# A recurrence in halves of rows: both halves in the same order, half a pair apart

## The diff under test

On VectorE the halves take the same order of operations, the second half a pair later: products, the rank left over from the other half, sums, the other half's new state, the first rank. On TensorE `add_terms` moves ahead of `add_rank` in both halves, and `add_outers` of the second half to behind the first half's rank. GpSimd adds outer products of two steps only in the first half of a span (pairs 1 and 3 of eight) in place of four pairs of eight. The reciprocal and the dot sums on VectorE move one pair earlier.

```diff
--- before.py
+++ after.py
@@ -1774,9 +1774,9 @@
         OPS = 10
         READY = 8
         SUMMED = (1, 3)
-        SUMMED_HALVES = (0, 1)
+        SUMMED_HALVES = (0,)
         AHEAD = READY + 2 + len(SUMMED_HALVES)
-        L1, A0, D1, R0, A1, K0, R1, L0, K1, D0 = range(1, OPS + 1)
+        A0, L1, R0, D1, K0, A1, L0, R1, D0, K1 = range(1, OPS + 1)
         BEHIND = 5
 
 
@@ -2018,24 +2018,24 @@
             def products(g, m, pair, h, up=1):
                 q = g * PAIRS + pair
                 old = state[:, (m * PAIRS + pair - 1) % RING, :].rearrange("p (i j) -> p i j", j=D)
-                dve.wait_ge(chain, CHAIN + 1 + (q * OPS + D1 if h else (q - 1) * OPS + D0))
+                dve.wait_ge(chain, CHAIN + 1 + max(0, q * OPS + D1 if h else (q - 1) * OPS + D0))
                 dve.tensor_tensor(prod[:, h].rearrange("p v (i j) -> p v i j", j=D),
                                   old[:, rows[h], :].unsqueeze(1).broadcast_to(three_halves),
                                   three[g % 2][:, pair, :, :].unsqueeze(2).broadcast_to(three_halves),
                                   ALU.mult).then_inc(chain, up)
 
-            def sums_of(g, m, pair, h):
+            def sums_of(g, m, pair, h, up=1):
                 dve.wait_ge(chain, CHAIN + 1 + (g * PAIRS + pair) * OPS + (A1 if h else A0))
                 dve.tensor_reduce(u[:, pair, :, rows[h]],
                                   prod[:, h, 0:2].rearrange("p s (i j) -> p s i j", j=D),
-                                  AX.X, ALU.add).then_inc(chain, 1)
-
-            def rank_one(g, m, pair, h, step):
+                                  AX.X, ALU.add).then_inc(chain, up)
+
+            def rank_one(g, m, pair, h, step, up=1):
                 dve.wait_ge(chain, CHAIN + 1 + (g * PAIRS + pair) * OPS + (R1 if h else R0))
                 dve.tensor_tensor(rank[:, step, part_of[h]].rearrange("p (i j) -> p i j", j=D),
                                   u[:, pair, step, rows[h]].unsqueeze(2).broadcast_to(half_square),
                                   vectors(m, step, FB)[:, pair, :].unsqueeze(1).broadcast_to(half_square),
-                                  ALU.mult).then_inc(chain, 1)
+                                  ALU.mult).then_inc(chain, up)
 
             def new_state(g, m, pair, h, up=1):
                 q = g * PAIRS + pair
@@ -2058,21 +2058,25 @@
                         dve.wait_ge(pre, 1 + g * AHEAD + READY)
                         dve.wait_ge(firsts_copied, 1 + g + 1)
                     if last:
+                        products(g, m, pair, 0)
                         rank_one(*last, 1, 1)
-                    if last:
-                        products(g, m, pair, 0)
+                        sums_of(g, m, pair, 0)
                         new_state(*last, 1)
                     else:
-                        products(g, m, pair, 0, D1)
-                    sums_of(g, m, pair, 0)
+                        products(g, m, pair, 0, L1)
+                        sums_of(g, m, pair, 0, D1 - L1)
+                    rank_one(g, m, pair, 0, 0)
                     products(g, m, pair, 1)
-                    rank_one(g, m, pair, 0, 0)
+                    rank_one(g, m, pair, 0, 1)
                     sums_of(g, m, pair, 1)
-                    rank_one(g, m, pair, 0, 1)
+                    if pair % 2 == 0:
+
+                        dve.wait_ge(copied, COPIED + g * COPIES + pair // 2 - 1)
+                    new_state(g, m, pair, 0)
                     rank_one(g, m, pair, 1, 0)
-                    if pair == 2 and g >= 4:
+                    if pair == 1 and g >= 4:
                         invert(g - 4)
-                    if pair == 3 and ahead:
+                    if pair == 2 and ahead:
                         sum_dots(*ahead)
                     if pair == PAIRS - 1:
                         dve.wait_ge(dots_made, 1 + g + 1)
@@ -2080,14 +2084,10 @@
                         dve.tensor_tensor(from_u[m % 4][:], u[:, :, 0, :],
                                           dots[m % 4][:, :, 1, 0:1].broadcast_to([P, PAIRS, D]), ALU.mult)\
                            .then_inc(from_u_made, 1)
-                    if pair % 2 == 0:
-
-                        dve.wait_ge(copied, COPIED + g * COPIES + pair // 2 - 1)
-                    new_state(g, m, pair, 0)
 
             spans(part)
             end = before(NSPANS, 0, 0, 0)
-            rank_one(*end, 1, 1)
+            rank_one(*end, 1, 1, L1)
             new_state(*end, 1, D1 - L1)
 
             dve.wait_ge(chain, CHAIN + 1 + NSPANS * PAIRS * OPS + D1)
@@ -2192,7 +2192,7 @@
                     pe.wait_ge(pre, 1 + g * AHEAD + READY + of_halves[n // (PAIRS // 2)])
 
                 q = g * PAIRS + n
-                pe.wait_ge(chain, CHAIN + 1 + (q * OPS + D1 if h else (q - 1) * OPS + D0))
+                pe.wait_ge(chain, CHAIN + 1 + max(0, q * OPS + D1 if h else (q - 1) * OPS + D0))
                 summed = n // (PAIRS // 2) in SUMMED_HALVES and n % (PAIRS // 2) in SUMMED
                 for s in range(1 if summed else 2):
                     pe.matmul(added[h][:, 0:HALF], ident[:],
@@ -2228,19 +2228,19 @@
             def part(*at):
                 ahead, behind = there(*at, 1), there(*at, -2)
                 for n in range(PAIRS):
-                    add_outers(*at, n, 1)
                     add_decayed(at[0], n, 0)
-                    add_rank(at[0], n, 0)
                     if behind:
                         add_terms(*behind, 2 * n)
+                    add_rank(at[0], n, 0)
+                    add_outers(*at, n, 1)
                     add_decayed(at[0], n, 1)
+                    if behind:
+                        add_terms(*behind, 2 * n + 1)
                     add_rank(at[0], n, 1)
                     if n + 1 < PAIRS:
                         add_outers(*at, n + 1, 0)
                     elif ahead:
                         add_outers(*ahead, 0, 0)
-                    if behind:
-                        add_terms(*behind, 2 * n + 1)
 
             spans(part)
             for g in range(NSPANS - 2, NSPANS):
```

## The computation

```python
def step(S, xs):
    r_t, w_t, k_t, v_t, a_t, b_t = xs
    sa = jnp.einsum('bhij,bhj->bhi', S, a_t)
    S = S * jnp.exp(w_t)[:, :, None, :] + sa[..., None] * b_t[:, :, None, :] + v_t[..., None] * k_t[:, :, None, :]
    o_t = jnp.einsum('bhij,bhj->bhi', S, r_t)
    return (S, o_t)
_, o = jax.lax.scan(step, S0, xs)      # 1024 steps
```

## The kernel as it stood

| | |
|---|---|
| time, median of 3 runs | 4228.82 us (4225.24 to 4230.47) |
| the profiled execution | 4263.54 us, span 4261.8 us |
| PE busy | 3772.3 us (89%) |
| DVE (VectorE) busy | 3103.4 us (73%) |
| ACT (ScalarE) busy | 2311.4 us (54%) |
| POOL (GpSimd) busy | 2100.2 us (49%) |

### One profiled run, no edit

One profiled execution on the slowest core, in us unless ns is written; L12 is line 12 of the kernel. 1 busy time (PEld: TensorE's weight loads), 2 busy tenths in 40 slices (PEclk: granted clock), 3 DMA queues, 4 the chain that ended last, 5 costly groups with the idle time before them and its releaser, 6 DMA issues. The chain is left out here.

```text
span 4261.8 us, 69860 instructions
## 1 busy us (share of the span) xinstructions
PE 3772.3 (89%) x22244; PEld 2610.1 (61%) x22244; DVE 3103.4 (73%) x8550; ACT 2311.4 (54%) x7477; POOL 2100.2 (49%) x1867
## 2 busy tenths in 40 slices
PE   5999999999997689699959999999999999957698
PEld 2344444444443656466637888888888888847465
DVE  4778778778773501289959999999999999958210
ACT  1666666666665511277623666666666666623211
POOL 2212212212211522133349999999999999803322
PEclk7999999999998589799979999999999999977799
DMA  4323323323243524145452323332323232168142
GB/s 114 81 73 84 85 75 82 84 76 83 74 107 91 187 92 134 48 184 208 176 153 32 43 37 44 36 45 36 44 36 45 36 44 36 23 185 268 55 135 79
DMA packets 466732, 378.00 MB, mean 89 GB/s; under 512 B 298861, under 2 KB 424586, under 8 KB 460229
## 3 DMA queue, kind: packets, MB, share of 16 engines
q1 hardware_dynamic: 454084, 348.38, 33.4%
q0 software_dynamic: 12288, 25.28, 1.8%
HBM read 221.61 MB, written 159.58 MB: 89 GB/s over the span
## 5 line engine op out<-in xcount | busy, mean ns | idle before, releaser
L750 DVE TENSOR_REDUCE at_neg_max<-at_slot 128x1 f32<-128x512 f32 (+3 forms) x1216 | 745.4, 654 | 247.6 <-PE at_slot L542 244.7
L672 ACT ACTIVATE at_prob<-at_slot 128x512 f32<-128x512 f32 (+1 forms) x1216 | 631.4, 577 | 354.5 <-PE at_slot L562 353.5
L2218 PE MATMUL sc_ps_o<-sc_terms,sc_ident 128*128 128x256 f32 x2048 | 608.3, 381 | 2.0 <-DVE sc_o_buf L2004 2.0
L2198 PE MATMUL sc_added<-sc_outer,sc_ident 128*128 128x128 f32 x3072 | 543.0, 286 | 67.1 <-POOL sc_outer L1919 47.4
L390 POOL TENSOR_SCALAR_AFFINE_SELECT at_prob<-at_prob 128x512 f32<-128x512 f32 x256 | 163.2, 638 | 887.5 <-ACT at_prob L672 887.3
L2110 ACT ACTIVATE sc_seen<-sc_state 128x512 f32<-128x512 f32 x256 | 269.6, 1053 | 540.7 <-DVE sc_prod L2022 535.5
L2022 DVE TENSOR_TENSOR sc_prod<-sc_state,sc_three 128x384 f32<-128x384 f32 x1024 | 559.3, 546 | 3.7 <-POOL sc_from_v L1904 3.7
L2198 PEld LDWEIGHTS sc_added<-sc_outer,sc_ident 128*128 128x128 f32 x3072 | 442.0, 191 | 155.2 <-issue 74.5
L2035 DVE TENSOR_TENSOR sc_rank<-sc_u,sc_pack 128x128 f32<-128x128 f32 x2048 | 529.6, 279 | 0.4
L2207 PE MATMUL sc_added<-sc_rank,sc_ident 128*128 128x128 f32 x2048 | 449.9, 301 | 69.2 <-DVE sc_rank L2035 68.5
L1934 POOL TENSOR_TENSOR sc_terms<-sc_seen,sc_pack 128x1024 f32<-128x1024 f32 (+2 forms) x288 | 491.7, 1743 | 0.0
(11 more groups left out here) (309 smaller groups left out, 6840.8 us busy)
## 6 DMA issues: line engine op xcount, KB each, us to landing
packed<-pr_pack SPq DMA_DIRECT2D x16, 3072.0 KB
sc_pack<-packed SPq DMA_DIRECT2D x512, 96.0 KB, 3.7
parts<-at_parts SPq DMA_DIRECT2D x96, 256.0 KB
f_up_w<-in_ffn_wi SPq DMA_DIRECT2D x16, 1024.0 KB
f_down_w<-in_ffn_wo SPq DMA_DIRECT2D x16, 1024.0 KB
at_q_stack<-parts SPq DMA_DIRECT2D x32, 384.0 KB
at_k_stack<-parts SPq DMA_DIRECT2D x32, 384.0 KB
slots<-at_no_row SPq DMA_DIRECT2D x2, 4128.0 KB
```

Source lines behind the costliest of these rows:

```text
L672: act.activation(prob[:, first:first + n, q1 - tiles * P:q1], ps[:, 0:n * tiles * P].rearrange("p (n k) -> p n k", n=n), ACT.Exp)\
L750: dve.tensor_reduce(neg_max[:, chunk, qt, h:h + n], ps[:, 0:n * tiles * P].rearrange("p (n k) -> p n k", n=n), AX.X, ALU.max, negate=True) ...
L2198: pe.matmul(added[h][:, 0:HALF], ident[:], outer[m % 2][:, 2 * n + s, h * HALF:(h + 1) * HALF], start=(s == 0), stop=False)
L2218: last = pe.matmul(ps_o[m % 2][:], ident[:], by_column[:, n], start=first, stop=last_one)
```

## Timing with the edit

Run time went down by 1.1%.

The changed kernel takes 4184.03 us, median of 4 runs (4181.24 to 4185.19), against 4229.65 us (4225.24 to 4231.14) for the kernel before in the same comparison: a ratio of 0.9893, 95% interval [0.9876, 0.991], 45.6 us less. The predicted time was 4202 us and the range ended at 4188.

What follows compares the result with a forecast made beforehand. The prediction took VectorE to bound the recurrence. Removing its wait in each span (22 to 27 us) and small lateness in other pairs (some 3 us) was to give 4202 us, range 4188 to 4222.

Steps and rivals of the forecast that it cites:

- VectorE bounds the stage: Recurrence: VectorE, busy 984.23 of 1000 us, keeps the same instructions, so only its waits or late starts can be won.
- one visible wait: First pair of a span: new state's addition waits for TensorE, about 0.42 us late; removing it wins 22 to 27 us.
- small lateness elsewhere: Other pairs of a span: lateness of a few hundredths on VectorE, whose removal may add some 3 us.
- 0.65 us lie between the end of the first half's rank and its new state: First half, old order: about 0.65 us from rank to addition; new order some 0.9 us, so each span's wait should go.
- idle time shows what can be won: VectorE in the recurrence: the wait seen is 14.4 us per 1000 us, in some 42 spans, 0.34 us each.
- TensorE has room for 0.9 us more a span: TensorE: four more outer-product additions a span, 0.9 us in 23.75, against slack of 1.3 us by busy time.
- GpSimd's spared addition buys nothing: GpSimd: one addition a span is spared, but no one waits for it, so by itself it wins nothing.
- The terms moved ahead of the ranks: TensorE: terms run while it would wait for the rank, helping each span's wait go; no separate size given.
- way to lose: TensorE, terms ahead of ranks: 1024 halves about 0.1 us late, some 75 us net, 4300 us; chance of slower 0.06.

## Review

### Why the prediction was wrong by its size

Forecast were 4202 us, in a range from 4188 to 4222; measured were 4184.0, against 4229.7 before. The main cause of the 45.6 us: VectorE set the pace of the recurrence, and in the old order came to some new states before TensorE had them ready: once in each span of 16 steps by 0.42 us, for 28 us in all, and in five of the span's eight pairs by 0.01 to 0.04 us, for 13 more. The new order of both engines leaves room everywhere, and VectorE's instructions now follow each other without a gap. From its first product to its last the recurrence went from 1523.7 to 1478.2 us.

- That VectorE bounds the stage and the change leaves its work as it was, so that only its waits can be won: right. In the changed kernel it is busy in 899.82 of 900 us.
- That one visible wait, in the first pair of each span of 16 steps, would go, for 22 to 27 us: right in place and cause, and nearly in size. With the two products that cause it moved elsewhere in the kernel before, and nothing else changed, the kernel took 4200.96 us, 28.3 us less.
- That small lateness elsewhere adds "some 3 us": this is the step that failed. The changed kernel is 17 us faster than the one with only those two products moved. The prediction's own words, a few hundredths in other pairs, come to some 10 us if five pairs of each span are meant; 3 us had no working. Of the 17, 13 are shown to be the first half's new state in the five pairs of a span where no reciprocal, dot sum or output product hides it: an extra instruction ahead of it, 320 times in all, cost 48.4 us, and in the changed order, where nothing is late, 61.3. From start to start the two ranks before it took 0.425 us where 0.395 is free, and the state itself 0.210 where 0.198 is. The other 4 us were not taken apart by a run. By starts, some 2 of them come from the reciprocal, which now stands in front of a product and not of a state: the product behind it takes 0.41 where others take 0.465, and the state behind it had saved only 0.016.
- The reason for that failure is one comparison left out. The prediction counted that in the old order 0.65 us lie between the end of the first half's rank and its new state, and about 0.9 in the new. It never asked how much TensorE needs. The trace of the kernel before shows it, in one of those five pairs:

```profile
2715.78 0.28 DVE L2035 TENSOR_TENSOR sc_rank<-sc_u,sc_pack 128x128 f32<-128x128 f32 x1
...
2716.12 0.49 PE L2207 MATMUL sc_added<-sc_rank,sc_ident 128*128 128x128 f32 x2 [0.27 <-DVE sc_rank L2035]
...
2716.71 0.30 DVE L2044 TENSOR_TENSOR sc_state<-sc_added,sc_rank 128x128 f32<-128x128 f32 x1
```

  The rank ends at 2716.06, TensorE starts at once, and the state follows 0.65 us after the rank's end. That is all the room the old order had: it was not slack but the length of the way through TensorE. Start to start VectorE's own instructions from that rank to the state take 0.92 us, and the way took 0.93 in two of the five pairs and 0.96 in the three where VectorE also waits for ScalarE's copy there. In each the state starts a fixed time, 0.092 or 0.122 us, behind TensorE's semaphore event. VectorE's own rank signals only 0.02 us before TensorE's, so by estimate a faster TensorE alone would not have won all of this; the new order puts distance behind both.
- That idle time shows what can be won: wrong, for this engine. Rows of VectorE overlap the next start by about 0.08 us, so a start that is late by less leaves no idle time. Idle was 14.4 us in 1000, or 22 us over the stage; by starts, 0.72 us in each span of 23.77 could be won, 46 us.
- That TensorE has room for 0.9 us more a span, and that GpSimd's spared addition buys nothing: right. With GpSimd adding as before the changed kernel took 4182.6 us, with no addition at all 4180.7, against 4184.0.
- The change was forecast as one thing, and it works only as one. The new order of VectorE alone made the kernel 25 us slower than before, at 4254 us, because TensorE then had outer products that wait for the second half's state ahead of the first half's rank; the new order of TensorE alone took 4336 us. The terms moved ahead of the ranks, which the prediction thought a cause of the gain, brought 8 us of it: with the outer products moved alone the kernel took 4191.8 us. The forecast's way to lose (new states late on TensorE's account) is real, but lies in those half-made orders.

### What to carry to other kernels

Where one engine is full and a short trip through another lies between two of its instructions, compare two times: what stands between them on the full engine, and the length of the trip (here 0.92 us from the start of a rank to the start of the state against 0.93 to 0.96 by way of TensorE). If they are about equal, each round is late by hundredths, and the gain is found only from start to start: take the shortest interval of each kind, add them up over a period, and set the sum against the period. When two chains share an in-order engine, shift them by half a period and order the helper so that nothing that waits for one chain stands ahead of what the other needs next; try both orders together. And an engine that nobody waits for is still worth freeing if the full engine's work can go there: with GpSimd's additions gone and the dot sums moved to it the kernel took another 38 us less, at 4145.8; with the additions put back GpSimd was full, and the kernel took 4204.9.

### What the runs showed of the hardware

A product of two operands in SBUF on VectorE, beside a GpSimd that is busy in 665 of 900 us, took 1.4 us on average where the same shape with one operand in PSUM takes 0.28: its 320 rows run from 0.27 to 2.29 us. One of them, and the GpSimd rows around it:

```profile
2725.88 1.89 DVE L2084 TENSOR_TENSOR sc_scratch<-sc_scratch 128x128 f32<-128x128 f32 x1
```

```profile
2723.95 3.67 POOL L1913 TENSOR_TENSOR sc_outer<-sc_pack 128x2048 f32<-128x2048 f32 x1
2727.70 1.27 POOL L1922 TENSOR_TENSOR sc_outer<-sc_outer 128x512 f32<-128x512 f32 x1
```

It ends at 2727.77, 0.15 us after GpSimd's instruction, which had begun before it, ended at 2727.62. So it was in 317 of the 320: a GpSimd instruction was running when the product began, and the product's row ended 0.144 to 0.153 us after that instruction did. The other three, with none running, took 0.27 to 0.28 us. The Trainium skill, page "SBUF — State Buffer", section "Who interferes with whom", has this: a VectorE instruction with both inputs in SBUF contends with a GpSimd instruction that reads SBUF, the ports they share are an exclusive lock, and the order of issue decides which of the two blocks. The trace agrees. The same section says that a VectorE instruction with at most one input in SBUF (outside certain faster modes) does not contend with GpSimd. That fits the product with one operand in PSUM at 0.28 us, and may be why every VectorE operation on two tensors in this loop has one of them (`state`, `u` or `added`) in PSUM; none of those was tried with both in SBUF.

The same skill, page "Perfetto Trace Analysis", section "Optimization Strategy", advises to find the gaps between slices on the limiting engine. Here that finds one wait, 22 us of idle time over the stage and 28 us when it was removed, of the 46; the rest has no gap, as VectorE's rows overlap by 0.08 us.

A fill of 16 columns with zeros took 0.07 us by its row but lengthened a span by only some 0.01 us each. The product behind a reciprocal of 16 columns took 0.41 us from start to start in place of 0.465. So the length of a row on VectorE is not what the instruction costs. One power of 16 columns on GpSimd took 2.9 us, as long as four of its products of 256 columns at 0.73.
